# A new order of the head's loads and products, and an earlier branch on the flag at the end

**Profiler page.** How to read it: one execution, slowest core, us unless ns; L and a number is a source line. 1 busy time by engine, 2 the same in 40 slices (tenths; PEclk the granted TensorE clock), 3 DMA queues, 4 the chain that set the end, 5 groups by cost and what they waited for, 6 DMA issues and landing times.

```text
span 617.2 us, 5685 instructions
## 1 busy us (share of the span) xinstructions
PE 603.0 (98%) x1970; PEld 344.5 (56%) x1970; DVE 472.7 (77%) x683; ACT 417.5 (68%) x297; POOL 186.9 (30%) x80
## 2 busy tenths in 40 slices
PE   7799999999999999999999999999999999999995
PEld 6644444444444444555555655655655656558994
DVE  2577879797887879986787697796787786887733
ACT  3387686868686786648884783883893884865850
POOL 0387796978879796200000000000000000000000
PEclk9799999999999999999999999999999999999998
DMA  8999999999999990047898399387486685783000
GB/s 236 336 343 343 336 281 314 273 327 276 323 292 309 291 236 1 1 137 193 234 248 241 107 252 254 100 244 220 135 252 174 172 243 147 210 242 110 2 17 19
DMA packets 141181, 130.65 MB, mean 212 GB/s; under 512 B 9443, under 2 KB 141158, under 8 KB 141158
## 3 DMA queue, kind: packets, MB, share of 16 engines
q1 hardware_dynamic: 74982, 66.22, 38.9%
q10 hardware_dynamic: 66176, 64.17, 37.4%
HBM read 128.27 MB, written 2.10 MB: 211 GB/s over the span
## 4 chain that ended last, share of the span: by engine, by line
PE 95%; DMA 2%; ACTq 1%; ACT 1%; DVE 0%; issue 0%; DVEq 0%
PE acc L939 36%; PE acc L953 33%; PE stage L962 10%; PE stage L961 10%; PE stage L953 2%; DMA x_rows<-in_x_dram 2%; PE to_rows L968 1%; PE to_rows L967 1%; ACTq L462 1%; PE stage L907 1%; PE to_rows L924 1%; ACT a_cols L525 0%; PE to_cols L913 0%; PE stage L902 0%; ACTq L465 0%
## 5 line engine op out<-in xcount | busy, mean ns | idle before, releaser
L592 DVE STREAM_TRANSPOSE a_cols<-a_rows 128x2048 f32<-128x2048 f32 x128 | 294.5, 2306 | 87.8 <-PE stage L962 53.0
L939 PE MATMUL acc<-a_cols,rhs 128*128 128x512 f32 x512 | 221.1, 592 | 0.7 <-ACT a_cols L525 0.7
L953 PE MATMUL acc<-a_cols,x_rows 128*128 128x512 f32 (+1 forms) x512 | 216.2, 565 | 0.0
L359 POOL TENSOR_TENSOR a_cols<-a_cols 128x1536 f32<-128x1536 f32 x64 | 175.3, 2749 | 63.7 <-DVE a_cols L592 62.7
L939 PEld LDWEIGHTS acc<-a_cols,rhs 128*128 128x128 f32 x512 | 96.7, 190 | 119.4 <-issue 119.4
L525 ACT ACTIVATE a_cols<-a_cols 128x2048 f32<-128x2048 f32 x64 | 122.4, 1912 | 53.4 <-POOL a_cols L359 52.3
L953 PEld LDWEIGHTS acc<-a_cols,x_rows 128*128 128x128 f32 x512 | 96.0, 189 | 86.3 <-issue 81.0
L541 ACT ACTIVATE a_rows<-a_rows 128x4096 f32<-128x4096 f32 x32 | 116.0, 3624 | 25.6 <-DVE a_cols L592 12.6
L961 PE MATMUL stage<-masks,x_hi 128*128 128x512 f32 (+1 forms) x288 | 126.8, 449 | 0.0
L544 ACT ACTIVATE a_rows<-a_rows 128x4096 f32<-128x4096 f32 x32 | 116.0, 3623 | 1.0
L962 PE MATMUL stage<-masks,x_lo 128*128 128x512 f32 (+1 forms) x288 | 103.1, 367 | 0.0
(11 more groups left out here) (103 smaller groups left out, 238.9 us busy)
## 6 DMA issues: line engine op xcount, KB each, us to landing
a_rows<-in_adj_dram SPq DMA_DIRECT2D x120, 512.0 KB, 9.0
a_rows<-in_adj_dram ACTq DMA_DIRECT2D x120, 512.0 KB, 10.1
out_dram<-n_rows SPq DMA_DIRECT2D x28, 64.0 KB, 8.5
x_rows<-in_x_dram SPq DMA_DIRECT2D x6, 128.0 KB, 4.1
x_rows<-in_x_dram ACTq DMA_DIRECT2D x6, 128.0 KB, 5.4
x_rows<-in_x_dram SPq DMA_DIRECT2D x4, 64.0 KB, 2.1
x_rows<-in_x_dram ACTq DMA_DIRECT2D x4, 64.0 KB, 2.4
diag<-in_adj_dram SPq DMA_DIRECT2D x16, 1.0 KB
```

The source lines that it names most:

```text
L359: nc.gpsimd.tensor_tensor(part, part, part, ALU.mult).then_inc(squared_pool, 1)
L592: nc.vector.transpose(half_out(hs), half_in(s, h % HALVES)).then_inc(turned[layer], 1)
L939: last = nc.tensor.matmul(acc[parity][:], rhs[:, b, :], a_cols[:, h % HSLOTS, k, :], start=(b == 0), stop=(b == BLOCKS - 1))
L953: last = nc.tensor.matmul(sums, x_rows[:, b, :], rows(a_cols[:, h % HSLOTS, k, :]), start=(b == 0), stop=(b == BLOCKS - 1))
```

**Old kernel.**

| what | us |
|---|---|
| median of 3 runs | 618.94 (618.13 to 620.25) |
| the profiled execution | 618.95 |
| its span in the trace | 617.2 |
| TensorE busy | 603.0 (98%) |
| VectorE busy | 472.7 (77%) |
| ScalarE busy | 417.5 (68%) |
| GpSimd busy | 186.9 (30%) |
| mean granted TensorE clock | 0.991 |

**Task.**

```
sim  = tanh(adj * adj); A = the 350 largest of each row of sim where adj > 0
h2   = tanh(x @ W_proj + b_proj)
x1   = layernorm(x + relu(A @ (h2 @ W_gcn) + b_gcn))
pos, neg = (adj > 0) @ x1, (adj < 0) @ x1
out  = layernorm(x1 + [pos, neg] @ node_weight + node_bias * diag(adj)
                    + (adj @ x1) @ edge_weight + edge_bias * diag(adj))
```

**Patch.** In the head, x's second part (on ScalarE's queue the second and third) is loaded ahead of the weights, and b_gcn's column comes last, under a semaphore of its own. USES has a new order: the hidden products and right-hand sides of the groups before x's last part stand ahead of its first turn, and eight products of ones stand in front of the wait for that part. VectorE's first three transposes of adj move with it, the last turn is copied by ScalarE, and the right-hand sides copied by ScalarE are those of groups 1 to 3. ScalarE issues one load of adj after each hidden tanh from group 3 on and after each tanh of the first chunk, and squares the first half after the hidden tanh of group 6. At the end VectorE raises the flag as soon as it is known, reads it and branches, with the last rows done in both branches; SP branches ahead of its waits for the stores. The second part's rows go to another bank, and TensorE's wait for the first part's normalisation is gone.

```diff
-    EARLY = [("turn", 7), ("rhs", 4), ("rhs", 6)]
+    ACT_FIRST = 3
+    KEEP_WARM = 8
+    EARLY = [("rhs", 4), ("rhs", 5), ("rhs", 7)]
...
         last_rows = [to_rows[:, 0:PARTS[0][1], :],
-                     to_cols[:, 0:PARTS[1][1] * F].rearrange("p (t f) -> p t f", f=F)]
+                     acc_m[1 - LAST[2]][:, 0:PARTS[1][1] * F].rearrange("p (t f) -> p t f", f=F)]
...
-        for k in range(GROUPS):
-            USES += hids[k:k + 1] + rhss[max(k - 2, 0):max(k - 1, 0)] + turns[k + 2:k + 3]
-        USES += rhss[GROUPS - 2:]
-        by_dve = [k == "turn" or (k == "rhs" and g not in (1, 3)) for k, g in USES]
+        for k in range(X_LAST):
+            USES += hids[k:k + 1] + rhss[max(k - 2, 0):max(k - 1, 0)] + turns[:X_LAST][k + 2:k + 3]
+
+        USES += rhss[X_LAST - 2:X_LAST - 1] + turns[X_LAST:X_LAST + 1] + rhss[X_LAST - 1:X_LAST] + turns[X_LAST + 1:]
+        for k in range(X_LAST, GROUPS):
+            USES += hids[k:k + 1] + rhss[k - 1:k] * (k > X_LAST)
+        USES += rhss[GROUPS - 1:]
+        by_dve = [(k == "turn" and g < GROUPS - 1) or (k == "rhs" and g not in (1, 2, 3)) for k, g in USES]
...
             load_x(0)
+            load_x(1)
             sp.dma_start(w_pg[:, 0, :], w_proj).then_inc(proj_loaded, 16)
             sp.dma_start(b_col[:, 0:1], b_proj.rearrange("(p a) -> p a", a=1)).then_inc(proj_loaded, 16)
-            for part in range(1, X_FIRST):
+            for part in range(2, X_FIRST):
                 load_x(part)
...
             with when_failed(sp):
+                all_stored()
...
+            all_stored()
+
...
+            load_x(1)
+            load_x(2)
             act.dma_start(w_pg[:, 1, :], w_gcn).then_inc(gcn_loaded, 16)
-            act.dma_start(b_col[:, 1:2], b_gcn.rearrange("(p a) -> p a", a=1)).then_inc(gcn_loaded, 16)
-            for part in range(1, X_FIRST):
+            for part in range(3, X_FIRST):
                 load_x(part)
             load_piece((0, 0), 0)
             for part in range(X_FIRST, len(X_PARTS)):
                 load_x(part)
 
+            act.dma_start(b_col[:, 1:2], b_gcn.rearrange("(p a) -> p a", a=1)).then_inc(b_gcn_loaded, 16)
...
-                    if g >= 2:
-                        load_quarter((0, 0), g // 2, ACT_QUARTERS[g % 2])
+
+                    if g >= ACT_FIRST:
+                        load_next()
+                    if g == 6:
+                        square_rest(0)
+                elif kind == "turn":
+                    nc.scalar.copy(group(feat_t, g), bank_of(n)).then_inc(stage_act, 1)
...
-                    if h % HALVES == HALVES - 1 and chunk is not LAST:
+                    if h % HALVES == HALVES - 1 and before and chunk is not LAST:
                         load_piece(rows_of(0, next_of(chunk)), h // HALVES)
...
                         .then_inc(tanh_done, 1)
+                    if not before:
+                        load_next()
+                if not before:
+                    load_next()
...
-            last_norm(0)
-            last_sums_m(1)
-            last_norm(1)
-
-            dve.wait_ge(normed, NORMS)
             dve.wait_ge(stats_step, 6)
             nc.vector.memset(held_at[:], 0.0).then_inc(flag_ready, 1)
 
+            def last_rows_done():
+                last_norm(0)
+                last_sums_m(1)
+                last_norm(1)
+
+
             with when_failed(dve):
+                last_rows_done()
+                dve.wait_ge(normed, NORMS)
+
...
+            with dve.Else():
+                last_rows_done()
+
...
                 if kind == "turn":
+                    if g == X_LAST:
+
+                        for _ in range(KEEP_WARM):
+                            nc.tensor.matmul(bank[:, 0:P], ones[:], ones[:], start=True, stop=True)
                     pe.wait_ge(x_loaded[part_with(g * TILES)], 16 * QUARTERS)
...
-                    pe.wait_ge(stage_dve, count_of("turn", g))
+                    emptied(pe, USES.index(("turn", g)))
...
-                        pe.wait_ge(gcn_loaded, 32)
+                        pe.wait_ge(gcn_loaded, 16)
...
-
-                pe.wait_ge(ln_step, LN_STEPS * 2 * CHUNKS)
                 part_y(1)
```

More of the change, by code:

```diff
@@ L220, in build @@
         gcn_loaded = sem("gcn_loaded")
+        b_gcn_loaded = sem("b_gcn_loaded")
         wl1_loaded = sem("wl1_loaded")
@@ L300, in build @@
         GROUPS = BLOCKS // TILES
+        X_LAST = sum(X_PARTS[:X_FIRST]) // TILES
         turns, hids, rhss = ([(kind, g) for g in range(GROUPS)] for kind in ("turn", "hid", "rhs"))
         USES = turns[:2]
-        for k in range(GROUPS):
-            USES += hids[k:k + 1] + rhss[max(k - 2, 0):max(k - 1, 0)] + turns[k + 2:k + 3]
-        USES += rhss[GROUPS - 2:]
-        by_dve = [k == "turn" or (k == "rhs" and g not in (1, 3)) for k, g in USES]
+        for k in range(X_LAST):
[5 more added lines that the diff above has]
+        by_dve = [(k == "turn" and g < GROUPS - 1) or (k == "rhs" and g not in (1, 2, 3)) for k, g in USES]
         HEAD = [stage[0][:], stage[1][:], stage[2][:], stage[3][:], to_cols[:],
@@ L434, in _, with all_stored @@
                                  n_rows[SQ * q:SQ * (q + 1), LAST[2], at:at + tiles, :]).then_inc(stored[LAST[2]], 16)
-            sp.wait_ge(stored[0], 16 * QUARTERS * (CHUNKS // 2))
-            sp.wait_ge(stored[1], 16 * QUARTERS * (CHUNKS // 2 + 1))
+            def all_stored():
+                sp.wait_ge(stored[0], 16 * QUARTERS * (CHUNKS // 2))
+                sp.wait_ge(stored[1], 16 * QUARTERS * (CHUNKS // 2 + 1))
             with when_failed(sp):
+                all_stored()
                 def g_load0(t, at):
@@ L480, in _, with load_next, square_rest @@
                 load_x(part)
+            act.dma_start(b_col[:, 1:2], b_gcn.rearrange("(p a) -> p a", a=1)).then_inc(b_gcn_loaded, 16)
             act.wait_ge(proj_loaded, 32)
+            waiting = iter([(rows_of(0, chunk), s, q) for chunk in ((0, 0, 0), (1, 0, 1)) for s in range(PIECES)
+                            for q in ACT_QUARTERS][len(ACT_QUARTERS):])
+            def load_next():
+                load_quarter(*next(waiting))
+            def square_rest(n):
+                rest = flat(a_cols, n % HSLOTS)[:, SQ_POOL:]
+                act.wait_ge(turned[0], n + 1)
+                nc.scalar.activation(rest, rest, ACT.Square).then_inc(squared_act, 1)
             for n, (kind, g) in enumerate(USES):
@@ L494, in _ @@
                                    bank_of(n).rearrange("p (b f) -> p b f", f=F)).then_inc(stage_act, 1)
-            act.wait_ge(gcn_loaded, 32)
+            act.wait_ge(b_gcn_loaded, 16)
             def relu_out(chunk):
@@ L516, in layer0 @@
                     act.wait_ge(turned[0], n + 1)
-                    if h % HALVES == HALVES - 1 and chunk is not LAST:
+                    if h % HALVES == HALVES - 1 and before and chunk is not LAST:
                         load_piece(rows_of(0, next_of(chunk)), h // HALVES)
-                    rest = flat(a_cols, hs)[:, SQ_POOL:]
-                    nc.scalar.activation(rest, rest, ACT.Square).then_inc(squared_act, 1)
+                    if h or before:
+                        square_rest(n)
                     if h == 7 and before:
```

**After the run.** The edit hardly moved the run time (-0.38%).

The changed kernel takes 616.26 us (median of 16 runs, 614.48 to 626.28) against 619.09 us before (16 runs, 617.86 to 620.76): a ratio of 0.9962, with an interval of 0.9949 to 0.9974. It is faster by 2.8 us at the median, and in these rounds its executions lie further apart. One of the 16, at 626.28, is a disturbed run that the ratio leaves out. The profiled execution took 615.21 us, the third fastest of the 16, with a span of 613.4 us; that of before took 618.95, near its median. So the two traces differ by 3.8 us, one microsecond more than the medians.

What follows compares the result with a forecast made beforehand. A chain up to the first product of layer 0's sums was taken to bound the kernel there, with TensorE gapless afterwards. 618.9 - 4.0 (head) + 0.3 (stall) - 1.0 (end) = 614.2 us, range 612.6 to 616.6.

Steps and rivals of the forecast that it cites:

- an earlier start of the sums: Head: work moved ahead of the wait for x's last part starts layer 0's sums near 27.8 us, 4.0 us gained.
- the landing of x's last part: Head: x's last part lands at 20.3 us, no earlier after the change, as it waits behind adj's first piece.
- The end: Kernel's end: SP's flag read and branch run while the last stores are in flight, about 1 us gained.
- VectorE's branch: After the flag: under 4 us costs nothing; rival: some 8 us plus starved loads gives about 621 us, slower 0.03.
- I allow 0.3 us for a stall: After the sums start: adj's later pieces must keep up with DMA full; 0.3 us lost to a stall.

**Why the prediction was right in its main cause and wrong in its size.**

The forecast was 614.2 us, a gain of 4.7 us: 4.0 from an earlier start of layer 0's sums, 1.0 from the end, less 0.3 for stalls. The gain at the median is 2.8 us, and 616.26 us lies near the top of the stated range of 612.6 to 616.6. In the two traces the gain is 3.8 us: 3.6 from the start, 1.5 from the end, less 1.3 for stalls.

**The main cause of the gain was foreseen: an earlier start of the sums.** From there to the end TensorE is busy almost without a gap, so the start counts nearly in full. The sums started at 28.18 us instead of 31.80, 3.6 us earlier. They wait for x's last part, the last of x to land. In the head (the products that make layer 0's right-hand sides), one hidden product and two groups of right-hand sides now come before it, and eight idle products of ones fill the wait for it. The clock stayed at 2.4 GHz (four products in 1.06 us, against 1.91 at the lower level of 1.2 GHz in the kernel before), and TensorE took 6.6 us from its first instruction on that part to the sums, where it had taken 11.5. No run parts the idle products from the new order.

**That 3.6 us came so close to 4.0 is in part luck.** The forecast had the sums start 7.5 us behind the landing of x's last part, and took the landing from the trace of before, at 20.3 us. The sums started 6.7 us behind it, 0.8 us less, and it landed at 21.5 us, 1.2 us later; the two misses nearly cancel. Whether the new order of loads delays the landing stays open: in six traces with the new head it came between 20.5 and 22.7 us, in three with the old one at 19.9, 20.2 and 22.9.

**The end, right, and a little more than forecast.** SyncE reads the flag and branches while the last stores are in flight. With the new end put alone into the kernel before, the time was 617.54 us against 618.63 (ratio 0.9977, 0.9965 to 0.999): 1.1 us, and 1.5 us by the traces, where 1.0 was forecast. VectorE's branch, which opened a gap of 3.83 us after the flag, cost nothing, as the forecast had it for anything under 4 us; only 0.30 us of the idle time before the second part's copy was left.

**The step that failed: "I allow 0.3 us for a stall".** This term measured 1.3 us in the trace of the changed kernel and 1.7 us in a second trace of it. I had read that DMA is full (share 1.10) and asked only whether the pieces of adj would land in time. That kind of stall is 0.36 of the 1.31 us, close to the allowance. The other 0.95 us is a wait that the forecast did not have: a full queue holds the engine that issues. ScalarE took 5.09 us to issue two loads at 52 us, sat 3.23 us without work, copied the first chunk's sums late, and TensorE waited 0.80 us for them. Before, the same issues took 0.92 us, as the sums ran 3.6 us later against the same supply of bytes. Three runs bear on it (the traces of the first two are of the fastest of eight executions each):

- With that pair of loads put behind the copy, TensorE ran from 27.87 us to the turn of the first chunk's rows without a gap, although the next pair still took 4.43 us to issue. The time was 615.48 us (618.82 for the kernel before in the same rounds), against 615.83 for the changed kernel (618.63 before): the trace shows that the wait is gone, the times are too close to show what it is worth.
- With half of the bytes in the first two chunks, the loss was 0.0 us, and the time 614.91 us. The kernel before gained nothing that can be measured by the same cut (ratio 0.9991, 0.9967 to 1.0016).
- With ScalarE's loads issued as before, in pairs at every second half of the first chunk and not one behind each tanh, the time was 617.95 us: ScalarE was held 3.79 us already at 29 us, and TensorE waited 2.69 us. The one-load-per-tanh order, which the forecast gave no term of its own, is what keeps the head's gain; without it the rest of the new head is worth nothing that can be measured over the new end alone (617.54 us).

The hold is no property of the new head, though. With the new end alone, in an execution of 620.26 us whose x landed 2.7 us late, the old head's ScalarE was held 2.27 us by two issues that took 4.13, and TensorE waited 1.18 us. The sums meet the full queues when they start early, and also when the loads come late.

**A single execution was taken for the median.** The sum rests on one trace, and two things in it vary. Two profiled executions with the same code in the head had TensorE start on x's last part at 20.32 and at 23.00 us. And the 11.5 us from there to the sums is the longest of three traces of the old head: the others have 10.2 and 10.4 us, with the clock at its lower level for less of them, so that in those the new head's 6.6 us save 3.6 to 3.8 us and not 4.9. Fifteen of the changed kernel's 16 runs lie between 614.48 and 621.52 us, and its profiled run was the third fastest: the traces differ by 3.8 us, the medians by 2.8. In the traces, all that varies lies ahead of the first chunk's turned rows, as the rest took 552.9 us in six traces with the new end; the seventh, with nearly all loads on one queue for two chunks, is another case. Halving the bytes behind it did not narrow the spread (612.99 to 617.19 us). How much of the missing 1.0 us at the median each of these takes stays open, and so does why the changed kernel's executions spread over 7 us in two sets of rounds; those of the kernel before spread over 2.9, 3.6 and 6 us in three sets.

The Trainium skill ("DMA: Bandwidth & Descriptors", section "Issuing engines are not separate DMA queues") says that issuing on several engines saves only the sequencer's time to initiate a DMA, usually small against the DMA itself. The trace agrees where the queue has room, as an issue takes 0.32 us there against some 13 us to landing, and disagrees where it is full: a pair took 5.09 us.

**What to carry to other kernels.**

Where an engine both computes and issues loads, starting the compute earlier against the same supply of bytes can lengthen its issues (here from 0.92 to 5.09 us for a pair); look at how long each issue takes, and put the loads behind the piece of work that another engine waits for next. An end that waits for stores can read its flag and branch while they fly (1.5 us by the traces). Before a gain of a few microseconds is summed from one trace, look in a second execution at the time at which the first loads land and at the granted clock behind it: here the landing moved by 2.7 us and what lies behind it by 1.3, more than two of the sum's three terms.

**What had not been expected of the hardware.**

- With nearly all loads on one queue the core moved fewer bytes than with two, at the same share of busy time. With ScalarE's loads issued by SyncE in the second and third chunk, the core moved 221 to 230 GB/s at a share of 1.12, against 303 to 333 GB/s at 1.10 to 1.11 with both queues in the same stretches, and the kernel took 643.49 us (the profiled execution 652.08). The Trainium skill ("DMA: Bandwidth & Descriptors", section "Rules for kernel authors") says that spreading DMAs over issuing engines does not help bandwidth, as they share 16 engines; for these quarter loads of 32 partitions and 512 KB the measurement says otherwise, and it decides. Whether it is the number of queues or which quarters are in flight together, no run here parts.
- The gap between VectorE's last instruction at the flag (the memset that tells the engines of it) and its first work in the branch was 3.83 to 3.97 us in all seven traces with the new end. The Trainium skill ("Advanced Engine Details and Errata", section "Control Flow Timing") gives about 108 ns for a compare-and-branch; the gap also holds a wait and the read of the flag, and no run here parts it.
